# Slot 0's contractions dealt among the steps of slot 1's layer 1, and tile 1 turned later

**Profile.** The page is one execution under the profiler, slowest core; times in us unless marked ns, Lnnn a source line. Parts: engine busy times, 40 slices in busy tenths (PEclk is TensorE's granted clock), DMA queues, the critical chain, the costliest instruction groups (busy, mean ns, idle before and its releaser), DMA issues.

```text
span 706.7 us, 11649 instructions
## 1 busy us (share of the span) xinstructions
PE 663.9 (94%) x4577; PEld 261.4 (37%) x4577; DVE 502.6 (71%) x491; ACT 315.7 (45%) x529; POOL 364.8 (52%) x388
## 2 busy tenths in 40 slices
PE   1278989999999999999999999999999999999998
PEld 0122233343334333343334333343334333343355
DVE  6057767868988576688888667587888569487950
ACT  1062444465455452545455453544545453434243
POOL 6777777777777777717575653716566000000000
PEclk9999999999999999999999999999999999999999
DMA  9006487765776657467776747367777637366600
GB/s 156 7 7 126 84 142 139 142 123 99 150 133 129 127 101 138 61 126 128 146 132 137 130 81 138 64 134 130 134 141 141 124 59 142 65 128 131 127 8 1
DMA packets 94084, 77.93 MB, mean 110 GB/s; under 512 B 53222, under 2 KB 62062, under 8 KB 94014
## 3 DMA queue, kind: packets, MB, share of 16 engines
q1 hardware_dynamic: 81741, 74.02, 55.8%
q0 software_dynamic: 12288, 3.17, 4.2%
HBM read 8.97 MB, written 3.15 MB: 17 GB/s over the span
## 4 chain that ended last, share of the span: by engine, by line
PE 84%; DVE 5%; POOL 3%; SPq 2%; DMA 2%; issue 2%; ACT 1%; DVEq 0%; ACTq 0%
PE acc L718 44%; PE acc L708 11%; PE ring L687 5%; DVE prod L566 4%; PE misc L737 4%; PE misc L748 3%; PE ring L701 3%; PE ring L766 3%; POOL emb L260 3%; SPq L215 2%; PE misc L726 2%; PE misc L678 2%; DMA x1w<-x 2%; PE ring L757 2%; PE ring L758 1%
## 5 line engine op out<-in xcount | busy, mean ns | idle before, releaser
L566 DVE TENSOR_TENSOR prod<-ring,x1w 128x1024 f32<-128x1024 f32 x384 | 443.1, 1216 | 138.0 <-PE ring L687 114.7
L260 POOL DMA_INDIRECT emb<-in_table,idx x384 | 364.6, 949 | 179.3 <-issue 146.6
L718 PE MATMUL acc<-prod,w 128*64 128x512 f32 x1536 | 368.8, 602 | 3.6 <-DVE prod L566 2.6
L297 ACT ACTIVATE squares<-ring 120x1024 f32<-120x1024 f32 x89 | 91.0, 1025 | 189.5 <-PE ring L701 189.4
L718 PEld LDWEIGHTS acc<-prod,w 128*64 128x64 f32 x1536 | 96.7, 136 | 193.1 <-issue 140.6
L708 PE MATMUL acc<-squares,w 120*64 120x512 f32 x384 | 97.5, 596 | 0.3 <-ACT squares L297 0.2
L344 ACT ACTIVATE gram<-misc 128x400 f32<-128x400 f32 x64 | 53.1, 897 | 9.6 <-PE misc L737 9.6
L285 ACT ACTIVATE x0p<-misc 48x256 fp32r<-48x256 f32 x120 | 45.4, 379 | 10.8 <-PE misc L678 8.5
L687 PE MATMUL ring<-x0p,wide 48*128 48x512 f32 x192 | 47.8, 495 | 0.5 <-ACT x1w L315 0.4
L687 PEld LDWEIGHTS ring<-x0p,wide 48*128 48x128 f32 x192 | 17.9, 183 | 77.2 <-issue 71.4
L708 PEld LDWEIGHTS acc<-squares,w 120*64 120x64 f32 x384 | 26.4, 137 | 50.9 <-issue 43.6
(11 more groups left out here) (78 smaller groups left out, 294.0 us busy)
## 6 DMA issues: line engine op xcount, KB each, us to landing
x1w<-x SPq DMA_DIRECT2D x248, 256.0 KB
emb<-in_table,idx POOLq DMA_INDIRECT x384
x_rows<-emb_t SPq DMA_DIRECT2D x16, 192.0 KB, 2.5
diag<-x_rows SPq DMA_DIRECT2D x128, 24.0 KB
w<-in_w SPq DMA_DIRECT2D x3, 384.0 KB, 6.7
wt<-in_wt SPq DMA_DIRECT2D x1, 512.0 KB, 5.6
wt1a<-in_wt SPq DMA_DIRECT2D x1, 256.0 KB, 6.6
idx<-in_ids SPq DMA_DIRECT2D x1, 180.0 KB, 3.3
```

The source lines that it names most:

```text
L260: nc.gpsimd.indirect_dma_start(out=emb[:, t % 2, f, :], out_offset=None, in_=x["tables"][f], in_offset=bass.IndirectOffsetOnAxis(ap=idx[:, ...
L297: nc.scalar.activation(squares[:, c, :], sums.rearrange("p k c -> p (k c)"), ACT.Square)\
L566: nc.vector.tensor_tensor(prod[:, (STEPS * q + s) % NZ, :], ring[n % 2].rearrange("p k c -> p (k c)"), x1w[:, q % 2, h, :], ALU.mult).then ...
L718: m = nc.tensor.matmul(acc[q % 2][H * k:H * k + H, :], w1[:, h * FGS + f, :], z[:, k * BLK:(k + 1) * BLK], start=s == 0, stop=s == STEPS - 1)
```

**Starting point.**

| | us |
|---|---|
| median of 3 runs | 709.33 (707.91 to 709.90) |
| the profiled execution's own time | 708.46 |
| its span | 706.7 |
| TensorE busy | 663.9 (94%) |
| VectorE busy | 502.6 (71%) |
| ScalarE busy | 315.7 (45%) |
| TensorE busy from 48 to 56 us | 5.98 of 8 |
| TensorE busy from 74 to 95 us | 20.80 of 21 |
| TensorE busy from 300 to 600 us | 299.98 of 300 |

**Reference program.**

```python
e = jnp.stack([tbl_f[ids[:, f]] for f in range(24)], axis=1)   # [2048, 24, 16]
Xk = e
for W in (W0, W1, W2):                                         # 64 features a layer
    Wr = W.reshape(24, H_prev, 64)
    Xk = jnp.einsum('bfd,bhd,fho->bod', e, Xk, Wr)
    outs.append(Xk.sum(axis=2))
z = jnp.concatenate(outs, axis=1)
h = jnp.concatenate([z, dense_ctx], axis=1)                    # [2048, 208]
h = relu(h @ W_top1 + b_top1); h = relu(h @ W_top2 + b_top2)
y = h @ W_top3                                                 # [2048, 1]
```

**Patch.** Slot 1's layer 1 is summed in `acc[1]` and no longer in `acc[0]`. A new function `slot_zero` stands for layer 1 of slot 1 and `slot(0)`: contractions 0 to 3 of slot 0 stand between the steps of layer 1, and contraction 4 ahead of its last sum. In `slot_one` the wait for the copy of x1 of slot 1 is written out, `turn(1)` moves from ahead of contraction 0 to behind contraction 3, contraction 4 moves ahead of the first pair sums of slot 2, and contraction 5 ahead of the third. On VectorE, `split_lo(1)` moves from behind product 0 of slot 1 to behind its product 3.

```diff
--- before.py
+++ after.py
@@ -149,7 +149,7 @@
 
         def x1_bank(p):
 
-            return acc[0 if p == 2 else (p + 1) % 2]
+            return acc[1 if p == 1 else 0 if p == 2 else (p + 1) % 2]
 
         def stores_of(t):
 
@@ -589,7 +589,7 @@
                         split_lo(t)
                     if s == 5 and t is not None and t <= 4:
                         split_lo(t)
-                    if s == 0 and q == 1:
+                    if s == 3 and q == 1:
                         split_lo(1)
                     if s == 7 and q < 2:
                         sum_x1(q)
@@ -913,21 +913,51 @@
                     pe.wait_ge(gram_copied, 2 * q)
                     sum_group(q // GP - 1)
 
+            def slot_zero():
+
+                contract(0, 0)
+                pe.wait_ge(x1w_spread, 3)
+                add_pairs(1, 0, None)
+                contract(0, 1)
+                pe.wait_ge(x1w_spread, 4)
+                spread_x0(1)
+                contract(0, 2)
+                pe.wait_ge(squared, 4)
+                add_pairs(1, 1, None)
+                layer1(1, 0)
+                contract(0, 3)
+                pe.wait_ge(squared, 5)
+                add_pairs(1, 2, None)
+                layer1(1, 1)
+                contract(0, 4)
+                layer1(1, 2)
+                contract(0, 5)
+                pe.wait_ge(multiplied, products_of(0))
+                spread_x0(2)
+                for s in range(6, 10):
+                    contract(0, s)
+                pe.wait_ge(multiplied, products_of(1))
+                spread_x0(3)
+                contract(0, 10)
+                contract(0, 11)
+
             def slot_one():
 
-                turn(1)
+                pe.wait_ge(x1_copied, 2)
                 contract(1, 0)
                 contract(1, 1)
                 pe.wait_ge(multiplied, products_of(2))
                 spread_x0(4)
                 contract(1, 2)
                 contract(1, 3)
+                turn(1)
+                contract(1, 4)
 
                 pe.wait_ge(turn_copied, 2)
                 add_pairs(2, 0, None)
                 pe.wait_ge(multiplied, products_of(3))
                 add_pairs(2, 1, 1)
-                contract(1, 4)
+                contract(1, 5)
                 pe.wait_ge(squared, 7)
                 add_pairs(2, 2, None)
                 pe.wait_ge(x2_copied, 1)
@@ -936,7 +966,6 @@
                 spread_x0(5)
                 layer1(2, 1)
                 layer1(2, 2)
-                contract(1, 5)
                 turn_x2(0)
                 contract(1, 6)
                 contract(1, 7)
@@ -990,17 +1019,8 @@
             spread_x1(2, pair)
             pe.wait_ge(x1w_spread, 2)
             spread_x1(3, ring[1])
-            pe.wait_ge(x1w_spread, 3)
-            add_pairs(1, 0, None)
-            pe.wait_ge(x1w_spread, 4)
-            spread_x0(1)
-            for c in range(1, 3):
-                pe.wait_ge(squared, 3 + c)
-                add_pairs(1, c, None)
-                layer1(1, c - 1)
-            layer1(1, 2)
+            slot_zero()
             pe.wait_ge(ones_done, 3)
-            slot(0)
             slot_one()
             for q in range(2, SLOTS):
                 slot(q)
```

**Forecast.** From 48 to 100 us layer 1's data path, with its DMA load, was taken to end TensorE's pauses. Slot 2's load some 7.5 us later, 0.5 us recovered, gave 709.3 + 7 = 716.3 us, range 711.5 to 719.0.

**Outcome.** Change in run time: +1.7%.

The changed kernel takes 721.79 us (median of 4 runs, 719.18 to 723.36) against 709.12 us before (4 runs, 707.91 to 709.90): 12.7 us slower by the medians, and a ratio of 1.0174 with a 95% interval of 1.0147 to 1.0200 over all runs. The profiled execution took 719.18 us with a span of 717.4 us, 10.7 us longer than before.

The account below looks back on a forecast made before the run.

Parts of the forecast that it names:

- Slot 1's load starts later: Slot 1's layer 1: five contractions ahead of its last x1 sum take 4.5 us, so its load starts about 3.6 us later.
- The turn of tile 1 comes behind contraction 3: Slot 1: turn at 78.4 us, 4.3 us to its last copy, so slot 2's x1 comes some 7.5 us later.
- Half a microsecond recovered of 7.5 us: Behind product 3 of slot 2, TensorE is full with few pauses, so only 0.5 us of the delay is regained.
- 709.3 + 7 = 716.3: Whole kernel: time before plus the delay of slot 2's load less 0.5 us recovered, giving 716.3 us.
- slot 0's earlier end gains nothing: Slot 0 ends earlier without gain, because slot 1's product 3 already waited for its load and started at 72.59 us.
- The strongest way to the other side: Slot 1's load lands as early, late turn hides, pauses are gained: 706.6 us; faster by over 0.3% had chance 0.08.

Follow-up runs that it names:

- half-wide fillers: The changed kernel with 15 idle-work matmuls of 128x256, half as wide as 128x512, added in TensorE's pauses of slot 1; 716.26 us.

**Why the direction was right and the time wrong.**

The main cause: the new order costs 7.1 us by two waits on the path of layer 1, and the pauses it opens let TensorE's clock fall to half, which costs another 5.5 us. The kernel went from 709.1 to 721.8 us; with fillers (short matmuls whose results nothing uses) in TensorE's pauses of slot 1, the order unchanged, it took 716.3 us. The prediction was 716.3 us, with 719.0 as its upper end.

- Slot 1's load starts later, because contractions 0 to 4 of slot 0 stand ahead of the last sum of its x1: forecast 3.6 us. This held, sized 0.6 us too large. With fillers, the copy of x1 that the load waits for came at 58.18 us where it was at 55.21 before, 3.0 us later, and product 3 of slot 1, which waits for the load's last part, moved by 3.1, from 72.59 to 75.70. With only this part of the change and fillers in the pauses the kernel took 3.8 us more than before; by its timeline about 1 us of that is contraction 4, which then stands on the path ahead of slot 2's pair sums.
- The turn of tile 1 comes behind contraction 3, and slot 2's pair sums wait for its copies. Forecast: pair sums at 82.7 us, 7.8 later than before, and slot 2's x1 some 7.5 us later. This held. With fillers the pair sums started at 82.38 us, 7.5 later, and slot 2's x1 was copied at 87.90, 7.5 us later than the 80.39 of before. With only this part and fillers the kernel took 3.7 us more.
- Half a microsecond recovered of 7.5 us, 7 us in sum: in the profile of the kernel with fillers, slot 2's load was 0.8 us quicker than before (its fourth product started 103.98 - 87.90 = 16.1 us after the copy began, 97.27 - 80.39 = 16.9 before), and the kernel cost 7.1 us. That this came so close is luck: the prediction gave no reason for this size, and without fillers the same load took 17.2 us.
- The step that failed is "709.3 + 7 = 716.3": the sum took contractions, sums and the turn at the durations of before, where the granted clock was 1.00, and had no term for the clock. The prediction also said that slot 0's earlier end gains nothing, and put it at no cost; but with slot 0 done at 66 us TensorE had only the contractions that wait for products of slot 1, and was busy for 4.3 us from 64 to 72 us in place of 6.9. It waited 1.79 and 1.93 us for products 0 and 1 of slot 1, and the clock fell in the second pause: 0.79 from 68 to 72 us, then 0.50 to 80 us, and, behind the wait for the copies of the turned tile, 0.58 from 84 to 88. What stands on the path then took up to twice as long: contraction 3 1.9 us to the next start in place of 1.0, and the turn with its copies 78.63 to 83.76 = 5.1 us in place of 4.3. From the pair sums to the copy of x1 it was 90.87 - 83.81 = 7.1 us against 5.5 before (74.88 to 80.39). These three add 3.2 us in the profiled execution, the quickest of the four (719.18 us, mean clock 0.990), which was 4.0 us slower than the profiled one with fillers. The others had 0.983 to 0.986 and 721.2 to 723.4 us; where their clock was down was not recorded, so the rest of the 5.5 us is not placed on the path.
- The strongest way to the other side, a load that lands as early as before and 706.6 us, did not occur: with the load's start 3.6 us later, the last part was used 2.9 us later (75.45 against 72.59), and VectorE stood waiting for each of the four parts.

The Trainium skill, "TensorE: Matmul & The Clock Gate", section "HAM oscillation — how this bites in real kernels", tells of a kernel whose matmul groups wait for DMA and which falls back to the half clock in each wait. This trace agrees in part: the clock fell to 1.2 GHz while contraction 1 waited for a product whose part of the load was late, but it had stayed at 1.00 through the wait of 1.79 us just before, and its second fall came behind a wait for ScalarE's copies. The waits of that kernel are given as some 3 to 5 us; here the pause in which the clock first fell was 1.93 us long. The section prices the loss as the throttled time times one half. By the windows from 68 to 92 us the half clock lasted about 13.6 us in the profiled execution, which by that rule would be an estimated 6.8 us. The rows show 3.2 us: TensorE was idle for part of that time, and contractions 1 and 2, though slow, ended ahead of the next wait. The measurement decides.

**What to carry to other kernels.**

Work that fills an engine's pauses is a loss where it stands ahead of the instruction that starts a long DMA on the critical path: find what the next slot's first wait ends on, and issue that first. When a reordering opens pauses on TensorE, even of 2 us as here, add a term for the clock to the sum, from rows of the work that follows, and widen the upper end of the range. A few matmuls with unused results, short enough to end ahead of the wait, tell the price of the order from the price of the clock; check in the timeline that a pause is left behind each of them.

**What the runs showed of the hardware.**

- The clock fell although none of TensorE's pauses in slot 1 of the changed kernel was longer than 2.2 us. The length of one pause does not tell it: the kernel before had pauses of up to 1.15 us there and one of 1.76 us ahead of 98.55 us, and kept 1.00 in its profile, and the changed kernel kept 1.00 behind one of 2.88 us ahead of 109.36. At half clock a matmul of a contraction took 1088 ns (median, 70.8 to 77.6 us) against 592 ns before.
- The clock also fell where kernels do not differ. In three of the seven profiles of the changed kernel and its variants it was down from about 41 to 45 us, in layer 1 of slot 0, and that layer's contractions took 4.49 us in place of 2.79. In the kernel before, run again, executions with a mean clock of 1.000 took 707.6 to 708.4 us, and the one with 0.993 took 711.9.
- The time at half clock varies from run to run: four executions of the changed kernel had mean clocks of 0.983 to 0.990 and took 723.4 to 719.2 us. With half-wide fillers it was 0.995 to 1.000 and 717.1 to 715.2 us, though some variants with fillers still spread over up to 4.0 us.
- A filler of 128x512 with 128 weight columns took about 0.95 us, where a contraction's matmul of 128x512 with 64 weight columns takes half of that start to start (two in about 0.9 us). Why was not tested.
